# Router biases ahead of the logits, two-byte choice masks, and zero products ahead of adjacency times xw

### Which function is being tuned?

```
ln  = layernorm(x)
agg = segment_sum(edge_weight[:, None] * ln[src], dst, 625)
h   = batchnorm((agg + (1 + eps) * ln) @ W1 + b1, g1, be1)
h   = batchnorm(h @ W2 + b2, g2, be2)
x   = x + h
xf  = layernorm(x)
logits = xf @ Wr + br                    # 625 x 64
topk_logits, topk_idx = top_k(logits, 2)
gates = softmax(topk_logits)
out   = sum over experts e of combine[:, e] * (relu(xf @ F1[e] + fb1[e]) @ F2[e] + fb2[e])
return x + out
```

### What was edited?

Six products of a zero matrix, 512 columns each, are put on TensorE ahead of the wait for the copied adjacency; they write a PSUM bank that is started anew afterwards. The router's biases are no longer added by one product per tile behind that tile's logits: two products, for four tiles and for one, write them into PSUM ahead of the logits, which then add to them. For this the logits move from banks 3 and 2 to banks 5 and 4, and the `keep_warm` runs write banks 6 and 3 in place of 4 and 5. `Sel` and `ixf` become float16, and `ixf` holds each value twice, so that the comparison reads and writes pairs.

```diff
@@ -131,7 +131,7 @@
         osel = sb("osel", [EXPERTS, PER, CAP])
         m8 = sb("m8", [NP, NT, 8])
         i8 = sb("i8", [NP, NT, 8], U32)
-        ixf = sb("ixf", [NP, TOPK, NT])
+        ixf = sb("ixf", [NP, TOPK, NT, 2], FP16)
         gt = sb("gt", [NP, 5, NT])
         Mb = sb("Mb", [NP, NT, EXPERTS], BF16)
         slf = sb("slf", [NP, TOPK * NT])
@@ -178,7 +178,7 @@
 
         (e_src, e_dst, e_f, vec, brow), (Sel, slm, LO, HI, HIt), (hr, hn, iota_t) = region("edge_rows", 2361, [
             [([EROWS, EP], I32), ([EROWS, EP], I32), ([EROWS, 6, EP], FP32), ([NVEC, 128], FP32), ([1, EXPERTS], FP32)],
-            [([NP, TOPK, NT, EXPERTS], FP32), ([NP, NT, EXPERTS], FP32),
+            [([NP, TOPK, NT, EXPERTS], FP16), ([NP, NT, EXPERTS], FP32),
              ([NP, TOPK * NT, 128], FP16), ([NP, TOPK * NT, ALL_UNITS], FP16),
              ([NP, TOPK * NT, ALL_UNITS], FP16)],
             [([128, 2, 4, 128], FP32), ([128, 2, HID], FP32), ([128, NODES + 1], FP16)]])
@@ -820,7 +820,7 @@
                                   ALU.subtract, ALU.mult).then_inc(s_xn, 1)
 
 
-            logits = [ps[3 - t // 4][0:NP, t % 4 * EXPERTS:(t % 4 + 1) * EXPERTS] for t in range(NT)]
+            logits = [ps[5 - t // 4][0:NP, t % 4 * EXPERTS:(t % 4 + 1) * EXPERTS] for t in range(NT)]
             for t in range(NT):
                 if t in (0, 4):
                     dve.wait_ge(s_lg, 1 + t // 4)
@@ -830,11 +830,12 @@
                 ins = dve.max_index(i8[:, t, :], m8[:, t, :], logits[t])
             dve.tensor_tensor(gt[:, 0, :], m8[:, :, 1], m8[:, :, 0], ALU.subtract).then_inc(s_ld, 1)
             dve.wait_ge(s_ld, 1)
-            link(dve.tensor_copy(ixf[:, :, :], i8[:, :, 0:TOPK].rearrange("p t k -> p k t")))
+            link(dve.tensor_copy(ixf[:, :, :, :], i8[:, :, 0:TOPK].rearrange("p t k -> p k t").unsqueeze(3).to_broadcast([NP, TOPK, NT, 2])))
             dve.wait_ge(s_cst, 5)
-            experts = iota_c[0:NP, 0:EXPERTS].unsqueeze(1).to_broadcast([NP, TOPK * NT, EXPERTS])
-            link(dve.tensor_tensor(Sel[:, :, :, :].rearrange("p k t e -> p (k t) e"), experts,
-                                   ixf[:, :, :].rearrange("p k t -> p (k t)").unsqueeze(2).to_broadcast([NP, TOPK * NT, EXPERTS]),
+            pairs = [NP, TOPK * NT, EXPERTS // 2, 2]
+            link(dve.tensor_tensor(Sel[:, :, :, :].rearrange("p k t (e two) -> p (k t) e two", two=2),
+                                   iota_c[0:NP, 0:EXPERTS].rearrange("p (e two) -> p e two", two=2).unsqueeze(1).to_broadcast(pairs),
+                                   ixf[:, :, :, :].rearrange("p k t two -> p (k t) two").unsqueeze(2).to_broadcast(pairs),
                                    ALU.is_equal))
             dve.tensor_tensor(Mb[:, :, :], Sel[:, 0, :, :], Sel[:, 1, :, :], ALU.add).then_inc(s_m, 1)
 
@@ -1092,6 +1093,8 @@
             pe.wait_ge(s_vc, 1)
             mm(ps[7][:, 0:16], zero[0:1, 0:128], zero[0:1, 0:16], start=True, stop=True).then_inc(s_adj, 1)
 
+            for _ in range(6):
+                mm(ps[7], zero[:, 0:128], zero[:, :], start=True, stop=True)
             pe.wait_ge(s_eva, 1)
             pe.wait_ge(s_evd, 1)
             for o in range(2):
@@ -1126,17 +1129,20 @@
                     ins = pe.transpose(back_rows(t)[:, k * 128:(k + 1) * 128], hT[:, k, t:NODES:NT], idt[:, :])
                     if k:
                         ins.then_inc(s_bt, 1)
+            pe.wait_ge(s_cst, 5)
+            pe.wait_ge(s_rt, 32)
+            for bank, n in ((5, 4), (4, 1)):
+                mm(ps[bank][0:NP, 0:n * EXPERTS], ones_f[0:1, 0:NP], brow[:, :].unsqueeze(1).to_broadcast([1, n, EXPERTS]),
+                   start=True, stop=False, skip_group_check=True)
             keep_warm(6, WARM[2])
 
             def logits(t):
                 pe.wait_ge(s_ntc, NT + t + 1)
-                place = ps[3 - t // 4][0:NP, t % 4 * EXPERTS:(t % 4 + 1) * EXPERTS]
+                place = ps[5 - t // 4][0:NP, t % 4 * EXPERTS:(t % 4 + 1) * EXPERTS]
                 for k in range(2):
-                    mm(place, nT[:, k, t * NP:(t + 1) * NP], wrs[:, k, :], start=(k == 0), stop=False)
-                return mm(place, ones_f[0:1, 0:NP], brow[:, :], start=False, stop=True)
-
-            pe.wait_ge(s_cst, 5)
-            pe.wait_ge(s_rt, 32)
+                    ins = mm(place, nT[:, k, t * NP:(t + 1) * NP], wrs[:, k, :], start=False, stop=(k == 1), skip_group_check=True)
+                return ins
+
             for t in range(NT):
                 if t < LN_DVE:
                     pe.wait_ge(s_xn, NT + t + 1)
@@ -1149,7 +1155,7 @@
                                        idt[0:NP, 0:NP])
                 ins.then_inc(s_nt, 1)
                 if t == 0:
-                    keep_warm(4, 1)
+                    keep_warm(6, 1)
                 else:
                     ins = logits(t - 1)
             ins.then_inc(s_lg, 1)
@@ -1174,20 +1180,20 @@
                              Mb[:, 0:n, :].rearrange("p t e -> p (t e)"), start=False, stop=(l == wide - 1))
                 return ins
 
-            keep_warm(5, WARM[3])
+            keep_warm(3, WARM[3])
             pe.wait_ge(s_cst, 5)
             pe.wait_ge(s_m, 1)
             ranks(7, NT + 1).then_inc(s_rk, 1)
             ranks(4, NT).then_inc(s_rk, 1)
 
-            keep_warm(5, WARM[4])
+            keep_warm(3, WARM[4])
 
             for m in range(TOPK * NT):
                 if m % NT == 0:
                     pe.wait_ge(s_lh, m // NT + 1)
                 ins = mm(ps[2][:, 0:ALL_UNITS], LO[:, m, :], HIt[:, m, :], start=(m == 0), stop=(m == TOPK * NT - 1))
             ins.then_inc(s_ix, 1)
-            keep_warm(5, WARM[5])
+            keep_warm(3, WARM[5])
             pe.wait_ge(s_gp, 1)
             for m in range(TOPK * NT):
                 ins = mm(ps[4][:, 0:PARTS * ALL_UNITS], LO[:, m, :], HIg[:, :, m, :],
@@ -1241,7 +1247,7 @@
                 if tiles[-1] == NT - 1:
                     ins.then_inc(s_cb, 1)
 
-            keep_warm(5, WARM[6])
+            keep_warm(3, WARM[6])
             pe.wait_ge(s_bic, 1)
             pe.wait_ge(s_ixc, 1)
             rows_T(0, 0, 0, 16)
```

### Where does the old version spend its time?

The page is one execution under the profiler, slowest core; times in us unless marked ns, Lnnn a source line. Parts: engine busy times, 40 slices in busy tenths (PEclk is TensorE's granted clock), DMA queues, the critical chain, the costliest instruction groups (busy, mean ns, idle before and its releaser), DMA issues.

```text
span 235.0 us, 4295 instructions
## 1 busy us (share of the span) xinstructions
PE 198.3 (84%) x1677; PEld 131.2 (56%) x1678; DVE 99.2 (42%) x292; ACT 43.0 (18%) x96; POOL 27.2 (12%) x58
## 2 busy tenths in 40 slices
PE   4767966998779966799999999999999985949863
PEld 1656844676678953365566555665556642626342
DVE  3999944057863770332434423344123320303022
ACT  2005223022334000120221202212022102101010
POOL 5100000000000018402221022210220000000000
PEclk9999997799998898899999999999999999999999
DMA  4999999999411425799999999999999999999403
GB/s 104 298 409 406 410 409 407 409 410 408 178 48 74 172 56 199 191 370 390 418 409 411 409 409 408 414 416 418 409 409 409 406 410 410 407 418 417 186 1 112
DMA packets 21596, 76.69 MB, mean 326 GB/s; under 512 B 2341, under 2 KB 3055, under 8 KB 21574
## 3 DMA queue, kind: packets, MB, share of 16 engines
q1 hardware_dynamic: 20304, 73.26, 79.5%
q0 software_dynamic: 816, 2.23, 3.0%
q10 hardware_dynamic: 452, 0.90, 1.2%
HBM read 75.08 MB, written 1.30 MB: 325 GB/s over the span
## 4 chain that ended last, share of the span: by engine, by line
PE 70%; DVE 15%; issue 6%; ACT 4%; DMA 2%; SPq 0%; DVEq 0%; POOLq 0%; ACTq 0%
PE banks L1237 17%; PE banks L1227 14%; PE banks L1208 13%; PE banks L1103 6%; PE banks L1215 4%; PE banks L1220 4%; PE banks L1059 2%; PE banks L1046 2%; DVE onehot_sources L713 2%; PE banks L1201 2%; PE banks L999 2%; DMA xn_or_hT<-xf_rows,idx 2%; PE banks L1135 1%; DMA edge_rows<-in_edge_weight 1%; DVE st L792 1%
## 5 line engine op out<-in xcount | busy, mean ns | idle before, releaser
L918 DVE COPY edge_rows<-banks 128x512 f32<-128x512 f32 x17 | 11.8, 692 | 80.8 <-PE banks L1208 80.8
L1237 PE MATMUL banks<-adjacency,windows 128*125 128x256 f32 x170 | 43.6, 389 | 1.3 <-ACT adjacency L583 1.3
L1237 PEld LDWEIGHTS banks<-adjacency,windows 128*125 128x125 f32 x170 | 29.5, 188 | 17.8 <-issue 14.8
L1208 PE MATMUL banks<-w_ring,onehot_sources 128*32 128x512 f32 x224 | 31.9, 621 | 7.5 <-issue 6.9
L1227 PE MATMUL banks<-w_ring,edge_rows 128*32 128x256 f32 x448 | 30.9, 382 | 0.7 <-ACT edge_rows L579 0.7
L469 POOL DMA_INDIRECT xn_or_hT<-xf_rows,idx x17 | 18.1, 1067 | 89.9 <-PE banks L1201 54.7
L579 ACT ACTIVATE edge_rows<-nT_xw 128x512 f32<-128x512 f32 x17 | 10.7, 631 | 75.9 <-DVE nT_xw L912 75.9
L1227 PEld LDWEIGHTS banks<-w_ring,edge_rows 128*32 128x32 f32 x448 | 14.8, 109 | 12.4 <-issue 5.4
L1208 PEld LDWEIGHTS banks<-w_ring,onehot_sources 128*32 128x32 f32 x224 | 8.3, 112 | 19.2 <-issue 17.5
L912 DVE TENSOR_TENSOR nT_xw<-banks,b1T 128x512 f32<-128x512 f32 x16 | 11.1, 691 | 14.5 <-PE banks L1215 14.5
L999 PE MATMUL banks<-ident 128*128 128x128 f32 x114 | 15.8, 298 | 0.0
(11 more groups left out here) (194 smaller groups left out, 214.6 us busy)
## 6 DMA issues: line engine op xcount, KB each, us to landing
w_ring<-in_L_ffn_W SPq DMA_DIRECT2D x54, 1024.0 KB, 18.7
adjacency<-in_L_ffn_W SPq DMA_DIRECT2D x3, 1024.0 KB, 18.9
gnn_parameters<-in_L_ffn_W SPq DMA_DIRECT2D x3, 1024.0 KB, 19.0
onehot_sources<-in_L_ffn_W SPq DMA_DIRECT2D x2, 1024.0 KB, 14.6
nT_xw<-in_L_ffn_W SPq DMA_DIRECT2D x2, 1024.0 KB, 12.0
w_ring<-in_L_ffn_W SPq DMA_DIRECT2D x4, 512.0 KB, 13.9
onehot_sources<-in_L_ffn_W SPq DMA_DIRECT2D x2, 512.0 KB, 15.9
nT_xw<-in_L_ffn_W SPq DMA_DIRECT2D x2, 512.0 KB, 14.1
```

Source lines behind the costliest of these rows:

```text
L918: dve.tensor_copy(hn[:, par, :], ps[1][:, 0:HID]).then_inc(s_hnc, 1)
L1208: ins = mm(ps[1][rows, 0:HID], xgT[:, par, k, rows], w1e(home, h)[:, k * HID:(k + 1) * HID], start=(k == 0), stop=(k == 1))
L1237: ins = mm(total(t), pick[:, par, t, :], ys[:, par, :], start=(isinstance(c, int) and c == 0 and t % 2 == 0), stop=False, skip_group_check ...
```

### How fast was the old version?

| | |
|---|---|
| time, median of 3 runs (lowest to highest) | 238.48 us (237.61 to 239.52) |
| profiled execution, its own time | 236.72 us |
| its span in the profile | 235.0 us |
| mean granted TensorE clock | 0.971 |
| busy TensorE / VectorE / ScalarE / GpSimd | 198.3 / 99.2 / 43.0 / 27.2 us |
| DMA, from 100 to 215 us of the span | about 410 GB/s |
| HBM read | 75.08 MB |

### What happened to the run time?

The kernel now needs 2.6% less time.

| | before | after |
|---|---|---|
| time, median of 4 runs each (lowest to highest) | 238.76 us (237.61 to 239.52) | 232.38 us (231.26 to 233.93) |
| ratio, with its 95% interval | | 0.9742 (0.9698 to 0.9787) |
| profiled execution, its own time | 236.72 us | 231.26 us |
| its span | 235.0 us | 229.5 us |
| mean granted clock | 0.971 | 0.970 |

0.0258 of 238.76 us is 6.2 us. All ratios here leave out runs more than 1.5% above the fastest of the same kernel (in the first four experiments one of ten runs with the zero products alone, seven with the biases, one with the masks, six without the zero products, and seven of 31 of the kernel before), while medians are over all runs, so a ratio and a median need not agree.

The account below looks back on a forecast made before the run. From about 97 us the expert weight stream, some 410 GB/s, was taken to pace the kernel, so gains before it count: 238.5 - 2.0 (adjacency stage) - 2.5 (router) = 234.0 us, range 231.5 to 236.8.

Parts of the forecast that it names:

- The zero products: Ahead of adjacency times xw: six products fill the wait of about 2 us, clock returns earlier; 2.0 us of 2.9 taken.
- Biases off the router's chain: Router: each of five tiles loses a bias product of 0.35 us on the chain, 1.75 us in all.
- Their replacement, said to be off the path: Ahead of the router: two bias products stand before warming squares that end ahead of the layer norm, so cost nothing.
- The warming squares behind the logits: Ahead of the ranks: eight squares, 3.61 us at half clock, take 1.8 us if the denser router keeps the clock.
- the better case: Router keeps the clock: ranks start 3.3 us earlier; if not, 1.75 us; 2.5 us taken.
- The masks: Router's mask compare: 825 ns with four-byte output, becomes two-byte like a line at 484 ns; 0.4 us.
- The first hidden product: Start of the expert units: ran at half clock too; no gain counted, clock falls after the shift add spread.
- One for one to the end: Serial stretch before the expert weight stream: microseconds won there should reach the end nearly one for one.
- the router's term of 2.5 us: Router's share of the sum, 2.5 us, taken between ranks starting 3.3 us earlier with the clock kept and 1.75 without.

### Why was the prediction right in kind and too small in size?

The forecast was 234.0 us, 4.5 us off 238.5; measured were 232.38 us beside 238.76, a ratio of 0.9742 (0.9698 to 0.9787), or 6.2 us. **The main cause is TensorE's clock in the serial stretch ahead of the expert units, with the bias products taken off the router's chain: at full clock the adjacency stage took 10.77 us in place of 13.67, and from its end to VectorE's first step on the rank products it took 25.07 us in place of 27.10.**

Two gains that nearly add up make the time, by the ratios: the changed kernel without its zero products was 3.2 us faster than the kernel before (ratio 0.9864, 0.9802 to 0.9925), and the zero products alone made it 2.1 us faster (0.991, 0.9867 to 0.9953). By the medians of all runs they do not add up: 0.7 and 1.8 us, where the whole change gave 6.4. The first of these ratios rests on four of ten runs; in the profiled one of the others the last units ran at half clock. With warming products (128 x 128 products with the identity) in the last waits for weights the ratios rest on all runs; they are 0.9874 (0.9808 to 0.9939) without the zero products and 0.9747 (0.9671 to 0.9823) with them, 3.0 us each. That the two parts add is shown with these warming products in place; without them it hangs on which runs are counted.

Eight kernels were profiled, one execution each: before, after, before with each of the three parts alone, after without the zero products, and after with the last waits filled, with and without the zero products.

**The zero products: right.** The forecast was that they fill the wait for the copied adjacency and that the clock comes back earlier; 2.0 us of a possible 2.9 were counted. Alone they gave 2.1 us by the ratio. In the profiled pair the whole 2.9 came: with them the stage ran at clock 1.00 from start to end and took 10.77 us in place of 13.67; and taken out of the changed kernel they raised the ratio from 0.9742 to 0.9864, 2.9 us. In all three profiled kernels with zero products the stage took 10.56 to 10.77 us, in all five without them 12.19 to 13.67. It ended at 49.6 to 50.1 us with them and at 51.3 to 52.3 without. They need not even run fast: in one execution the clock had fallen before they began, they took 2.19 us at 0.50, and the stage still ran in 10.56 us.

The stage without them took such different times because the clock did not fall and return at the same moment. In the 12.19 us stage it fell between 35 and 36 us and was back at 42; in the 13.67 us stage it fell between 37 and 38 and was back between 44 and 45. Set against the 10.77 us at full clock, the first leaves 1.4 us for the fill to win and the second 2.9, so the fill is worth the whole 2.9 only where the clock falls in the wait itself. The Trainium skill says in "TensorE: Matmul & The Clock Gate", section "What's actually happening", that the throttled clock is the default, that activity releases it, and that the release differs from run to run. The five profiles agree, with returns between 42 and 45 us.

**Biases off the router's chain: right.** Five bias products of 0.35 us were counted, 1.75 us. From the first transpose of the router to the warming squares behind the logits the chain took 6.74 us before (68.41 to 75.15) and 4.63 after (67.15 to 71.78), 2.1 us less.

**Their replacement, said to be off the path: wrong, by about 1.4 us.** The step was that the two bias products stand before warming squares that end ahead of the layer norm. The squares (warming products, 17 of them) end ahead of it only at full clock: then the chain after would have them end at 60.75 + 0.79 + 3.96 = 65.5 us, by this estimate, and the layer norm would have let the transpose begin at some 65.7. Before, they took 3.96 us at 1.00 and ended at 67.21, and the first transpose waited for the layer norm; after, the clock fell to 0.50 in them (62 to 64 us), they took 5.62 us, ended at 67.15, and held up the first transpose: of the 2.68 us gained by the end of the adjacency stage, 1.26 were left there. With the biases alone moved, the squares took 6.61 us and ended at 70.47, over 3 us after VectorE had begun to write the normed rows. In all five profiled kernels with the biases ahead the squares took 5.50 to 6.61 us and held up the first transpose; in the three without they took 3.96, 3.96 and 4.76 us and ended ahead of it. Why the clock falls there was not tried; the 4.76 us are those of the kernel with the zero products alone, where it fell to 0.50 too (60 to 62 us), so it does not take the moved biases.

**The warming squares behind the logits: right, the better case.** Counted as a chance: eight squares that took 3.61 us at half clock and held up the ranks would take 1.8 us if the clock stayed up. It did, and they took 1.98. In all five profiled kernels with the biases ahead they ran at 1.00, some 2.0 us, in the three without at 0.50, 3.61 to 3.71 us. With only the masks changed they still took 3.7 us and ended 1.8 us after the mask, and the kernel took what it took before (ratio 0.9991, 0.9938 to 1.0043).

**The masks: right in duration, and worth something only beside the rest.** The compare went from 825 to 492 ns, where 0.4 us were counted, and the sum behind it from 491 to 324 ns. Before, and alone, that is slack; with the logits earlier the four-byte masks stood on the chain (0.83 and 0.50 us, seen with the biases alone moved), and in the changed kernel mask and squares end together. The two lines together show what halved: from 320 to 640 elements the cost rose by 334 ns before (825 - 491) and by 168 after (492 - 324), and some 157 ns stayed. That two-byte operands read in pairs give two results per cycle is what the Trainium skill states in "VectorE: DVE Perf Modes", section "Mode 2×_1P — pack two bf16 into one 32-bit read". The 334 and 168 ns agree.

**The first hidden product: left to the spread, in fact 1.42 us.** It took 3.38 us at half clock before and 1.96 after. In all five profiled kernels with the biases ahead it took 1.96 us; in the three without, 3.38, 3.38 and 1.96. Why is open, and with it whether these 1.42 us belong to the change.

**One for one to the end: nearly right.** The step was that the weight stream starts when the first hidden product has freed its buffers and then paces the rest. That product ended 6.0 us earlier in the profiled execution, at 89.29 us in place of 95.30. The stream followed it: DMA rose from 82 to 262 GB/s at 97 us before, and from 82 to 291 at 91 us after. The last add came 5.4 us earlier, and the changed kernel still stood before its last weights (2.65 and 1.74 us). Where the other 0.6 us went is not shown; in between, the first unit's second product ran at half clock (3.46 us in place of 1.93). That these 5.4 us reach the end depends on the clock at the end as well: with the zero products alone the profiled execution reached the ranks 2.1 us earlier and still took 239.25 us, with products of the last unit at half clock.

So the router's term of 2.5 us was a loss of 1.4 ahead of it, not foreseen, against gains of 3.4 to the ranks, which makes 2.0; the term that was missing from the sum is the 1.4 of the first hidden product. Together they are some 3.4 us in the profile, 3.2 by the ratio of the kernel without zero products. That the time came so near the forecast is thus in part luck: a loss and a gain of the same size, neither of them counted, stood against each other.

### What carries over to other kernels?

A wait of TensorE ahead of a long product can be filled with wide products that depend on nothing: count the long stage at both clock levels, the difference is the most that the fill can be worth (2.9 us here, of which 2.1 came by the ratio of that part alone). A run of warming products must be sized by its length at half clock: where that reaches past the wait, the warming itself becomes the wait. Behind the last wait for a stream, nothing absorbs a product at half clock any more, so the last waits are worth a try: filling them took 2.0 us off the median of the kernel without zero products and nothing off that of the changed kernel.

### What did the runs show of the hardware that was not expected?

Products of zeros with zeros keep the clock or bring it back: the stage behind them was granted 1.00 from 40 to 43 us, where it had 0.50 before, and with the zero products alone the clock went from 0.50 at 37 to 38 us, while they ran, to 1.00 at 39 to 40. Whether products of other numbers do more was not tried.

The clock also fell while TensorE was busy without a gap by the profile, after a stretch of small float32 products (64 and 125 columns) in the router of the kernel before. Busy time by stretch of that kernel:

```profile
72.00:74.00 2.00, 2.00 (x16) 1.73 (x14) 0.36 (x3) 1.26 (x3) 0.00 (x0) 1.00 0.00 0
74.00:76.00 2.00, 2.00 (x12) 1.80 (x12) 1.66 (x14) 0.57 (x1) 0.00 (x0) 0.80 0.00 0
76.00:78.00 2.00, 2.00 (x12) 2.00 (x11) 1.83 (x6) 0.48 (x2) 0.00 (x0) 0.50 0.80 231
```

TensorE is busy for 2.00 of 2.00 us in each, and the granted clock goes from 1.00 to 0.50. The ends of products are modelled in this profile, so short gaps between them need not show. A full busy column does not say that the clock will stay up.
